# Causal self-attention with queries and keys projected already turned, two tiles of tokens at a time, and exponentials per head on ScalarE

## The diff under test

Queries and keys are projected with features on partitions, for 256 tokens (two tiles) at once. A unit is two heads: the first product holds the 64 even features of both, the second the 64 odd ones, so that the rotation exchanges two halves of a bank instead of two halves of a head, and no transpose follows. Ten units make a pair of tiles, five in each step. The scores are then sums of an even and an odd product over 64 partitions each. The maximum is folded into the bias of 16 exponentials, one per head, which also sum; GpSimd scales the result, two heads are transposed at once, and the values are multiplied in halves of 64 partitions. The stage now runs two tiles of projection ahead of the scores, in 12 steps instead of 10.

```diff
@@ -215,10 +217,13 @@
 
         ra = R1[:, 0:1024].rearrange("p (q n) -> p q n", q=2)
         rb = R1[:, 1024:2048].rearrange("p (q n) -> p q n", q=2)
-        qr = R1[:, 2048:4608]
-        qT = R1[:, 4608:7168]
-        oT = [R1[:, 7168:9216], R2[:, 1536:3584]]
-        h2T = R1[:, 9216:9472]
+        qk = R1[:, 2048:12288].rearrange("p (q u r n) -> p q u r n", q=2, u=NU, r=2)
+        v_d = [v.rearrange("p (b c n) -> p b c n", b=2, c=2) for v in (
+            vs[:, 0, :], vs[:, 1, :], R1[:, 12288:12800], R1[:, 12800:13312])]
+        e_d = e_sb[:, :].rearrange("p (j x k) -> p j x k", j=NH // 2, x=2)
+        aT_d = WM[:, n_m + P + S:n_m + P + S + 1024].rearrange("p (j n) -> p j n", j=NH // 2)
+        h2T = WM[:, n_m + P + S + 1024:n_m + P + S + 1024 + D]
+        oT = [R2[:, 1536:3584], aT[:, :]]
         h2r = R2[:, 0:4 * ROW].rearrange("p (q k n) -> p q k n", q=2, k=2)
 
         hs = R1[:, 0:3 * ROW].rearrange("p (q n) -> p q n", q=3)
...
             sp.dma_start(wq_low, w_qkv).then_inc(in_wq, 16)
             sp.dma_start(wo_low, w_o).then_inc(in_wo, 16)
 
-            for e, (done, count) in enumerate(((d_pj, 6 * NT), (d_wo, NT))):
+            for e, (done, count) in enumerate(((d_u, US * NT), (d_wo, NT))):
                 sp.wait_ge(done, count)
+                sp.wait_ge(d_v, NT)
                 sp.dma_start(WM[:, e * WF:(e + 1) * WF], w_f[e * P:(e + 1) * P, :]).then_inc(in_wf, 16)
 
...
+            def d_turn_x(p):
+                t = 2 * p
+                if p == 0:
+                    pe.wait_ge(c_atA, NT)
+                    dst = bank[6]
+                else:
+                    n = US * t
+                    pe.wait_ge(d_rope, n - 1)
+                    dst = bank[n % 2]
+                pe.wait_ge(normed, 3 * NT + t + 2)
+                for i in range(2):
+                    for k in range(KC):
+                        mm = pe.transpose(dst[:, i * D + k * P:i * D + (k + 1) * P], xn[:, i, k * P:(k + 1) * P], ident)
+                    mm.then_inc(t_x, 1)
 
             c_query(0)
...
+            def d_unit(s, i):
+                n, t = US * s + i, 2 * (s // 2)
+                u = n % NU
+                pe.wait_ge(c_xl, NT + t + 2)
+                if s < 2:
+                    pe.wait_ge(wq_lo, (6, 8, 9, 10, 11)[u // 2])
+                if n == 0:
+                    pe.wait_ge(c_vc, NT)
+                    pe.wait_ge(c_qc, NT)
+                after(pe, d_rope, n - 1)
+                for r in range(2):
+                    o = u * D + r * P
+                    terms = []
+                    for k in range(KC):
+                        w = [v[:, k, o:o + P] for v in wqkv]
+                        x_ = [v[:, :, k * P:(k + 1) * P] for v in (xT, xTl)]
+                        terms.append((w, x_))
+                    mm = products(bank[n % 2][:, r * D:(r + 1) * D].rearrange("p (t n) -> p t n", t=2), terms)
+                mm.then_inc(d_u, 1)
+
+            def d_project_v(t):
+                pe.wait_ge(c_xl, NT + t + 1)
                 if t == 0:
-                    pe.wait_ge(wq_lo, (6, 8, 9, 10, 11, 12)[g])
-                    if g == 2:
-                        pe.wait_ge(res, 3 * NT)
-                        pe.wait_ge(c_ctc, 2 * NT)
-                    if g == 0:
-                        pe.wait_ge(c_vc, NT)
-                if g == 0:
-                    after(pe, e_pos, t - 3)
-                after(pe, *((d_rope, 5 * t), (d_xp, t - 1), (d_oD, 4 * (t - 1)), (d_oD, 4 * (t - 1)),
-                            (d_rope, 5 * t + 1), (d_rope, 5 * t + 2))[g])
-                products(proj_bank(g), [(x_halves(m, k), [v[:, k, g * 512:(g + 1) * 512] for v in wqkv])
-                                       for k in range(KC)]).then_inc(d_pj, 1)
...
             def d_scores(t):
-                pe.wait_ge(d_qc, 5 * t + 5)
-                after(pe, s_sub, t)
-                pe.wait_ge(c_sub, NT)
+                p, o = t // 2, t % 2 * P
+                pe.wait_ge(d_qk, NU * (p + 1))
+                after(pe, s_exp, t)
+                pe.wait_ge(c_exp, NT)
                 pe.wait_ge(masked, 2)
                 causal = half(causal_h).rearrange("p (o k) -> p o k", o=1).to_broadcast([P, NH // 2, S])
                 for i in range(2):
                     pe.matmul(psc[:, i * 512:(i + 1) * 512].rearrange("p (h k) -> p h k", h=NH // 2),
                               half(ident_h), causal, start=True, stop=False)
+                for j in range(NH // 2):
+                    for r in range(2):
+                        for x in range(2):
+                            for b in range(2):
+                                v = slice(o + S * b, o + S * b + S)
+                                mm = pe.matmul(psc[S * b:S * b + S, x * 512 + j * S:x * 512 + (j + 1) * S],
+                                               qk[S * x:S * x + S, p % 2, 2 + j, r, v],
+                                               qk[S * x:S * x + S, p % 2, j // 4, r, v],
+                                               start=False, stop=(j == NH // 2 - 1 and r == 1))
+                mm.then_inc(d_sc, 1)
+
+            def d_turn_attn(t):
+                after(pe, d_oD, 4 * t)
+                if t == 0:
+                    pe.wait_ge(c_xl, NT + 2)
+                    pe.wait_ge(c_atD, NT)
+                for u in range(2):
+                    pe.wait_ge(s_w, 2 * t + u + 1)
+                    for i in range(4):
+                        mm = pe.transpose(bank[6 + u][:, i * P:(i + 1) * P], e_d[:, 4 * u + i].rearrange("p x k -> p (x k)"),
+                                          ident)
+                    mm.then_inc(s_t, 1)
+
+            def d_values(t):
+                pe.wait_ge(d_vc, 4 * min(t + 3, NT))
+                after(pe, d_xp, t)
+                after(pe, e_pos, t - 1)
+                for u in range(2):
+                    pe.wait_ge(s_cA, 2 * t + u + 1 if u == 0 else 2 * t + 2)
+                    for b in range(2):
+                        for x in range(2):
+                            out = bank[4 + 2 * u + x].rearrange("p (i n) -> p i n", i=4)[:, :, S * b:S * b + S]
+                            mm = pe.matmul(out, v_d[t % 4][S * x:S * x + S, b, u, :],
+                                           aT_d[S * x:S * x + S, 4 * u:4 * u + 4, S * b:S * b + S], start=True, stop=True)
+                            if b == 1:
+                                mm.then_inc(d_av, 1)
+
+            def d_outs(t):
+                pe.wait_ge(wo_lo, 4)
                 for h in range(NH):
-                    kv = NH + h // (NH // KV)
-                    for b in range(2):
-                        mm = pe.matmul(psc[S * b:S * b + S, h * S:(h + 1) * S],
-                                       qT[:, h * P + S * b:h * P + S * b + S],
-                                       qT[:, kv * P + S * b:kv * P + S * b + S],
-                                       start=False, stop=(h % 8 == 7))
-                mm.then_inc(d_sc, 1)
-
...
             def e_turn(t):
                 pe.wait_ge(e_h2, t + 1)
-                pe.wait_ge(d_rope, 5 * min(t + 3, NT))
+                pe.wait_ge(d_oD, 4 * min(t + 1, NT - 1) + 2)
                 after(pe, e_pos, t)
                 for k in range(KC):
-                    mm = pe.transpose(bank[0][:, k * P:(k + 1) * P], h2r[:, t % 2, 0, k * P:(k + 1) * P], ident)
+                    mm = pe.transpose(bank[5][:, k * P:(k + 1) * P], h2r[:, t % 2, 0, k * P:(k + 1) * P], ident)
                 mm.then_inc(e_T, 1)
 
...
+            for s in range(NT + 4):
+                a, o, q = s - 2, s - 3, s - 4
+                project, attn = s < NT, 0 <= a < NT
                 if attn:
+                    d_scores(a)
+                if q >= 0:
+                    e_turn(q)
+                if project:
+                    d_unit(s, 0)
+                    d_unit(s, 1)
+                if q >= 0:
+                    e_logits(q)
+                if 0 <= o < NT:
+                    d_outs(o)
+                if project:
+                    d_unit(s, 2)
+                    d_unit(s, 3)
+                if q >= 0:
+                    e_ranks(q)
+                if project:
+                    d_unit(s, 4)
+                    d_project_v(s)
                 if attn:
+                    d_turn_attn(a)
+                    d_values(a)
+                if s % 2 == 1 and s + 1 < NT:
+                    d_turn_x(s // 2 + 1)
 
             pe.wait_ge(e_pos, NT)
             pe.wait_ge(d_oD, 4 * NT)
...
+            def d_exps(t):
+                act.wait_ge(s_max, t + 1)
+                after(act, s_t, 2 * t)
+                after(act, s_rs, t)
+                for h in range(NH):
+                    x, j = divmod(h, NH // 2)
+                    ins = nc.scalar.activation(e_d[:, j, x, :], psc[:, h * S:(h + 1) * S], ACT.Exp,
+                                               bias=low_mx[:, h:h + 1], scale=1.0 / math.sqrt(HD),
```

(202 more changed lines are left out.)

270 lines of the change are left out of this document (38 added, 232 removed).

## The program it belongs to

```python
h = rmsnorm(x, ln_w)
q = (h @ wq).reshape(Bx, Sx, H, HD)      # H = 16 heads, HD = 128, Bx = 16, Sx = 64
k = (h @ wk).reshape(Bx, Sx, KVH, HD)    # KVH = 4
v = (h @ wv).reshape(Bx, Sx, KVH, HD)
q = apply_rope(q, cos, sin)              # r1 = x1*cos - x2*sin, r2 = x1*sin + x2*cos
k = apply_rope(k, cos, sin)              # on even and odd features
k = jnp.repeat(k, rep, axis=2)           # rep = 4
v = jnp.repeat(v, rep, axis=2)
scores = jnp.einsum('bqhd,bkhd->bhqk', q, k) / math.sqrt(HD)
scores = jnp.where(causal[None, None], scores, jnp.finfo(scores.dtype).min)
attn = jax.nn.softmax(scores, axis=-1)
o = jnp.einsum('bhqk,bkhd->bqhd', attn, v).reshape(Bx, Sx, H * HD)
x = o @ wo + residual
# then rmsnorm, logits = ht @ gate_w, top 2 of 8 experts, their feed-forward, and the residual
```

## Where the time went without the edit

| What | Before |
|---|---|
| Median of three runs | 698.72 us (698.36 to 699.28) |
| Profiled execution, its own time | 698.12 us |
| Its span in the trace | 696.2 us |
| TensorE busy, and its weight loads | 618.3 us (89%), 480.6 us (69%) |
| VectorE, ScalarE, GpSimd busy | 345.5, 234.9, 215.1 us |
| Rotary products of VectorE, 128x512 and 128x256 | 685 and 412 ns each |
| A 128x1 and a 128x256 activation of ScalarE | 203 and 418 ns each |

### Profiler output for the unedited kernel

The page is one execution under the profiler, slowest core; times in us unless marked ns, Lnnn a source line. Parts: engine busy times, 40 slices in busy tenths (PEclk is TensorE's granted clock), DMA queues, the critical chain, the costliest instruction groups (busy, mean ns, idle before and its releaser), DMA issues.

```text
span 696.2 us, 12461 instructions
## 1 busy us (share of the span) xinstructions
PE 618.3 (89%) x4046; PEld 480.6 (69%) x4047; DVE 345.5 (50%) x806; ACT 234.9 (34%) x468; POOL 215.1 (31%) x265
## 2 busy tenths in 40 slices
PE   6888999997896879898999999773999999999994
PEld 4588999986664667686877867662565666666662
DVE  4665654545986765685865956634111111111110
ACT  2722332233775325325344243331222222212221
POOL 2110110005885442535627436231111101111211
PEclk9979999999999799999999999985999999999998
DMA  9499000004200000000000002125015554435202
GB/s 343 160 261 250 20 1 1 2 0 182 123 2 1 0 1 2 2 1 16 1 17 9 9 16 108 68 100 181 15 31 188 180 182 150 120 122 172 46 16 77
DMA packets 21904, 55.28 MB, mean 79 GB/s; under 512 B 3008, under 2 KB 18368, under 8 KB 20160
## 3 DMA queue, kind: packets, MB, share of 16 engines
q1 hardware_dynamic: 17200, 47.95, 20.6%
q0 software_dynamic: 3504, 4.61, 3.6%
q10 hardware_dynamic: 1152, 2.10, 0.8%
HBM read 76.32 MB, written 15.16 MB: 131 GB/s over the span
## 4 chain that ended last, share of the span: by engine, by line
PE 53%; DVE 17%; POOL 10%; DMA 9%; issue 7%; ACT 2%; SPq 1%; POOLq 0%; DVEq 0%; ACTq 0%
PE p L374 10%; PE p L764 7%; POOL R L1652 7%; PE psc L764 7%; PE p L780 7%; DMA WM<-in_w_f_dram 6%; PE psc L374 4%; PE psc L657 2%; PE p L668 2%; PE p L540 1%; DVE R_halves L1444 1%; PE p L773 1%; DMA WM<-in_w_qkv_dram 1%; DVE e_sb L1274 1%; DVE sums L1278 1%
## 5 line engine op out<-in xcount | busy, mean ns | idle before, releaser
L1507 DVE TENSOR_TENSOR R<-R,psc 128x448 f32<-128x448 f32 x40 | 24.9, 621 | 125.0 <-PE psc L764 125.0
L374 PE MATMUL p<-WM_halves,xT_halves 128*128 128x352 f32 (+1 forms) x224 | 74.2, 379 | 0.0
L764 PE MATMUL p<-WM,R 128*128 (+1 forms) x160 | 68.7, 552 | 3.5 <-DMA WM<-in_w_f_dram 2.9
L764 PE MATMUL psc<-WM,R 128*128 (+1 forms) x160 | 66.7, 539 | 0.0
L780 PE MATMUL p<-WM,R 128*128 x266 | 60.5, 379 | 0.0
L780 PEld LDWEIGHTS p<-WM,R 128*128 128x128 f32 x266 | 50.5, 190 | 12.9 <-issue 7.1
L1062 ACT COPY R<-p 128x384 f32<-128x384 f32 (+1 forms) x39 | 20.7, 531 | 108.4 <-PE p L773 108.4
L1677 POOL DMA_INDIRECT summed<-R,ids x19 | 29.5, 1555 | 89.2 <-DVE R L1514 85.8
L1652 POOL TENSOR_TENSOR R<-R 128x512 f32<-128x512 f32 x40 | 51.1, 1293 | 16.4 <-DVE R L1382 13.5
L679 PE MATMUL p<-WM_halves,R_halves 128*128 128x256 f32 x384 | 50.4, 287 | 3.1 <-DVE R_halves L1444 3.1
L679 PEld LDWEIGHTS p<-WM_halves,R_halves 128*128 128x128 f32 x384 | 47.1, 191 | 8.6 <-issue 8.6
(11 more groups left out here) (210 smaller groups left out, 1288.7 us busy)
## 6 DMA issues: line engine op xcount, KB each, us to landing
WM<-in_w_f_dram SPq DMA_DIRECT2D x21, 2688.0 KB, 10.8
slots<-cst SPq DMA_DIRECT2D x64, 129.0 KB, 5.7
WM<-in_w_qkv_dram SPq DMA_DIRECT2D x1, 3072.0 KB, 10.0
WM<-in_w_b_dram SPq DMA_DIRECT2D x1, 2816.0 KB, 16.0
R<-slots SPq DMA_DIRECT2D x21, 129.0 KB, 2.4
WQ<-in_ctx_a_dram ACTq DMA_DIRECT2D x8, 256.0 KB, 7.8
WM<-in_w_o_dram SPq DMA_DIRECT2D x1, 2048.0 KB, 14.8
WM<-in_w_b_dram SPq DMA_DIRECT2D x1, 1408.0 KB, 18.6
```

Source lines behind the costliest of these rows:

```text
L374: mm = pe.matmul(out, half(a), half(b), start=(n == 0), stop=(n == len(terms) - 1))
L764: mm = pe.matmul(bank[2 * w + n][:, 0:HF], hsT[:, u, k * P:(k + 1) * P], WM[:, bass.ds(slot + o, HF)], start=(k == 0), stop=(k == KC - 1))
L1507: nc.vector.tensor_tensor(act_f[:, u, n * HF:(n + 1) * HF], silu_f[:, n, :], bank[2 + n][:, 0:HF], ALU.mult).then_inc(f_mul, 1)
```

## Measured

The edit saved 3.1% of the run time.

The kernel takes 677.12 us after the change (676.14 to 681.75, four runs), against 699.0 us before it in the same comparison (698.36 to 699.53). The ratio is 0.9691, with a 95% interval from 0.9643 to 0.9738: faster by 21.9 us. The profiled execution after the change is the slowest of its four, 681.75 us with a span of 679.9 us, so its trace shows 16.3 us of the gain. One execution of all those reported here stands apart, with 1124.16 us at a granted clock of 0.82, in the experiment that shortens the loop through VectorE before the change; its ratio leaves it out.

The account below looks back on a forecast made before the run. The prediction took TensorE to bound the stage: eight tiles at about 2.5 us less are 20 us, less 6 us for start and end, so 14 us gained. It forecast 685 us, range 670 to 700 us.

Parts of the forecast that it names:

- That TensorE sets the time in this stage before the change: Between about 250 and 450 us TensorE was held to set the time, busy about 26.8 of 28.1 us per tile.
- the 3.9 us VectorE loses: VectorE loses the softmax's subtraction, sum and weighting, about 3.9 us per tile; the forecast sum counts no gain from it.
- The twenty transposes at 3.2 us: Query and key transposes removed from TensorE: 3.2 us less per tile, 19.0 us over six tiles.
- The projection at 1 us more: On TensorE, 30 projection matmuls of 512 columns become 60 of 256; 1 us more per tile allowed.
- The scores at 0 to 2 us more, by overlap: Score matmuls go from 32 to 64 over half the rows: 0 to 2 us more, depending on the row halves' overlap.
- The values gaining a little: The products with the values may gain a little from the same overlap of row halves; no size given.
- The net of TensorE: TensorE's work per tile, removals less additions: 2 to 4 us less.
- weight transposes: Eight of sixteen transposes of the attention weights leave TensorE, at 0.16 us each: 1.3 us less per tile.
- One microsecond of new waits per step: In the steady steps, 1 us of new waits per tile, as the softmax chain is hidden only while TensorE has work.
- The sixteen exponentials: On ScalarE, sixteen small exponentials with accumulator reads at 0.19 us, some 7 us per tile; ScalarE stays below the limit.
- Six microseconds for start and end: Some 6 us lost: two tiles projected before the first scores, and nothing left to project at the end.
- The strongest way to the other side: Waits for exponentials and two-bank projection keep steps at 28 us; longer pipeline adds 8 us: 707 us; slower 0.13.

## Review

### Why the prediction came near, and which of its steps failed

The main cause of the 21.9 us has two parts, neither of which made the kernel faster alone. The change cuts a closed loop, in which the scores of a tile held up the rotation of the next one through VectorE's order of work (the rotation stood behind the softmax of the tile before), and it takes 5.3 us per step (one tile of 128 tokens) from TensorE, from 26.5 to 21.1 us. With the loop cut, that work sets the step, 22.6 us instead of 28.1, though a longer start takes back nearly half of what the seven steps win (15.2 of 33.0 us). The runs show both: a third of the projection left out of the kernel before (2.5 us of TensorE's work per step) left it at 697.7 us; the rotations put behind the softmax again in the kernel after brought it to 708.2 us with all of TensorE's savings in place; and twenty transposes per step added to it, with the score products of the two row halves issued one half after the other, brought it to 703.9 us with the loop still cut and TensorE at 25.0 us of work.

- **That TensorE sets the time in this stage before the change: wrong.** The prediction read it from a busy share of 19.11 in 20 us and held that the other engines wait for TensorE in turn. In the kernel before, the step was a loop that crosses four engines: 15.0 us from the scores over routing and softmax to the next tile's rotation, and 13.1 us over GpSimd's sums and the transposes to the next scores. One more maximum of 1.24 us on VectorE, which idles 8 us per step, lengthened each step by 1.2 us and the kernel by 9.7 us, and 2.5 us less of TensorE's work changed nothing. The chain of waits had shown it: the largest share of its stage was GpSimd's sums, 18.3%.
- **That the 3.9 us VectorE loses earn nothing by themselves: right in the sum for the changed kernel.** With subtraction and sum put back, the changed kernel took 677.1 us, the same as without. This is a balance, not an absence: three steps became 2.0 to 2.7 us longer, and the end, where one large exponential takes the place of sixteen, gave it back. The weighting was not put back. In the kernel before, the same work stood on the loop, which the prediction did not see.
- **The twenty transposes at 3.2 us: too large.** Transposes of the same number and shape, added to the changed kernel, kept TensorE busy for 2.1 us more per step and cost 13.2 us over the kernel. Their 0.16 us each had been read from a group whose busy time holds partial overlap with its neighbours: in the kernel before, each four of them kept the next instruction back by 0.36 to 0.50 us, 2.2 us per step, and not by the 0.60 to 0.66 us that four take from start to end.
- **The projection at 1 us more: too large, slightly.** It took about 0.3 us: 30 matmuls of 512 columns 0.23 us apart are 6.9 us, and 60 of 256 columns 0.12 us apart are 7.2 us.
- **The scores at 0 to 2 us more, by overlap: nothing more.** 64 products took 2.02 us as 32 did. With the row halves one after the other they took 3.71 us and the kernel 684.6 us. The Trainium skill (TensorE: Matmul & The Clock Gate, Part 3: Packing small matmuls) says that small matmuls on different tiles of the array run at the same time. The trace agrees for the scores, and the order of issue decides whether they can; the values took 2.0 us in either order.
- **The values gaining a little: too small.** They fell from 3.7 to 2.0 us, and not by the order of issue; why they fell is open. The net of TensorE came to 5.3 us per step where 2 to 4 were forecast: 2.2 us of query and key transposes, 1.4 us of weight transposes (forecast 1.3) and 1.7 us of values, less 0.3 us of projection, are 5.0 us of it.
- **One microsecond of new waits per step: came in part.** In the steps of 28.1 us before, TensorE idled 1.6 us. After, it idled 1.5 or 1.6 us in three of five full steps (those that both project and attend) and 2.5 and 2.7 us in the other two. The sixteen exponentials took 4.85 us on the chain, not 7, since each begins before the last has ended.
- **Six microseconds for start and end: too small.** From the first projection to the first scores it is 30.0 us where it was 14.8, 15.2 us more. The first projection also begins 6.2 us later in the trace, of which an open part belongs to the one execution: kernels with the same work up to there begin it up to 4.5 us earlier. The end cost nothing; from the last scores to the last count of the routing it is 2.2 us shorter.

So 685 us came from a gain per step that was half of the real one (2.5 against 4.7 us, from 188.2 to 155.2 us over seven steps) and a start that was under half of the real one. The two errors work against each other, and that the number came near is in part luck. The 2.5 us do not follow from the prediction's own terms either: the middle of 2 to 4 us less 1 us of waits is 2.0 us, which over its eight tiles and with its 6 us gives 689 us.

The strongest way to the other side was that each step waits for the sixteen exponentials and the two banks of the projection and stays at 28 us. The new kernel does not, but it is one move in VectorE's queue away from something like it: with the rotations behind the softmax again its full steps took 28.6 us in the mean and the kernel 708.2 us, where the prediction had named 707. The granted clock, which fell to 0.89 in one of these steps, had a part in that number that the prediction did not name.

### What to carry to other kernels

A share of 94% busy does not say that an engine sets the step. Follow the chain of waits from one repetition of an instruction to the next: if it leaves the busy engine, the step is a loop, and to take work from the busy engine may gain nothing until the loop is cut (here 2.5 of 26.5 us gained nothing). The cheapest test is to double one short instruction on an engine that looks idle, or to leave out some work of the busy one.

A pipeline lead cuts such a loop only if every engine's own order of work uses it. Put what the next stage waits for ahead of what only the present tile needs.

### What the runs showed of the hardware

- Fp32 products over 64 partitions, 64 by 64, overlap nearly in full when they alternate between the lower and upper row half: 128 instructions in 2.02 us, against 3.71 us when 64 on one half are followed by 64 on the other. Fp32 products of 64 partitions with 256 columns took 2.0 us for 16 instructions in either order, and the 8 instructions of 128 partitions with 512 columns in the kernel before had taken 3.7 us; the cause was not found out.
- VectorE and GpSimd block each other in the weighting, which both did on 64x1024 from the same tensors. In seven of the eight steps of the kernel before, VectorE's half took 1.2 us and GpSimd's, begun 0.01 to 0.13 us later, 2.9 to 3.0 us. Where GpSimd's began 0.2 us ahead, as it did once VectorE had less to do in front of it, it took 1.9 us and VectorE's 2.8 us; in the eighth step of the kernel before it began 0.02 us ahead and VectorE's half took 3.0 us. One of the seven:

```profile
392.34 1.21 DVE L1288 TENSOR_TENSOR bd<-e_sb,rsum 64x1024 f32<-64x1024 f32 x1
```

```profile
392.38 2.94 POOL L1577 TENSOR_TENSOR bd<-e_sb,rsum 64x1024 f32<-64x1024 f32 x1 [8.65 <-DVE rsum L1280]
```

The Trainium skill (SBUF — State Buffer, Who interferes with whom) states that a VectorE instruction with two inputs in SBUF contends with a GpSimd instruction that reads SBUF, and that the order of issue decides which of them blocks. The trace agrees: whichever began first took 1.2 us on VectorE or 1.9 us on GpSimd, and the other took about the sum of the two less what it began late.
